# Gathered rows of a product's second factor transposed by DMA instead of TensorE, and features stored with a partition's rows adjacent

**Trace summary.** The page is one execution under the profiler, slowest core; times in us unless marked ns, Lnnn a source line. Parts: engine busy times, 40 slices in busy tenths (PEclk is TensorE's granted clock), DMA queues, the critical chain, the costliest instruction groups (busy, mean ns, idle before and its releaser), DMA issues.

```text
span 802.7 us, 10401 instructions
## 1 busy us (share of the span) xinstructions
PE 725.9 (90%) x3808; PEld 397.8 (50%) x3808; DVE 279.4 (35%) x722; ACT 227.0 (28%) x426; POOL 147.4 (18%) x133
## 2 busy tenths in 40 slices
PE   3899999989979699999999989789876798998898
PEld 2556554465535555554445456444444343444355
DVE  5777675044375533110011011511233435115601
ACT  4566632122056432111011023520323211112311
POOL 5699800000024250210010000240030000000000
PEclk9999979999989999999999989999898999999799
DMA  8355279997003940410220003269328001100001
GB/s 295 134 189 205 103 313 405 369 324 265 1 1 119 403 135 1 158 60 33 64 78 26 27 27 158 79 226 396 125 72 314 1 1 29 77 1 7 1 1 53
DMA packets 33400, 105.84 MB, mean 132 GB/s; under 512 B 6104, under 2 KB 15216, under 8 KB 30032
## 3 DMA queue, kind: packets, MB, share of 16 engines
q1 hardware_dynamic: 27984, 82.35, 28.1%
q0 software_dynamic: 5376, 22.94, 8.3%
HBM read 75.12 MB, written 46.93 MB: 152 GB/s over the span
## 4 chain that ended last, share of the span: by engine, by line
PE 79%; DVE 9%; ACT 6%; DMA 3%; issue 2%; POOL 1%; DVEq 0%; ACTq 0%; POOLq 0%
PE ps L1401 21%; PE ps L1654 21%; PE ps L1358 6%; PE ps L1556 5%; PE ps L1314 4%; PE ps L1726 4%; PE ps L1354 3%; PE ps L1746 2%; PE ps L1509 2%; PE ps L1321 2%; PE ps L1387 2%; PE ps L1639 1%; ACT mid L817 1%; DMA big<-adj_unit,perm 1%; ACT mid L698 1%
## 5 line engine op out<-in xcount | busy, mean ns | idle before, releaser
L1401 PE MATMUL ps<-big,mid 128*128 128x512 f16 (+1 forms) x768 | 178.0, 391 | 7.4 <-DVE mid L967 2.6
L1654 PE MATMUL ps<-big 128*128 (+1 forms) x768 | 167.4, 379 | 2.4 <-DVE big L1224 2.0
L1401 PEld LDWEIGHTS ps<-big,mid 128*128 128x128 f16 (+1 forms) x768 | 76.3, 100 | 101.6 <-issue 22.0
L1654 PEld LDWEIGHTS ps<-big 128*128 (+1 forms) x768 | 74.7, 98 | 91.2 <-issue 2.9
L682 ACT ACTIVATE mid<-ps 128x512 f32<-128x512 f32 (+2 forms) x53 | 30.0, 590 | 245.3 <-PE ps L1654 137.7
L1321 PE MATMUL ps<-ident,ones 128*128 128x512 f16 x224 | 57.5, 400 | 0.4 <-DVE big L1126 0.4
L1556 PE MATMUL ps<-mid,big 128*128 128x512 f32 (+1 forms) x84 | 44.7, 638 | 10.1 <-ACT big L784 8.8
L1358 PE MATMUL ps<-mid 128*128 128x512 f32 x96 | 51.6, 620 | 0.0
L987 DVE SCALAR_TENSOR_TENSOR big<-ps,big 128x512 f16<-128x512 f32 x64 | 41.8, 686 | 25.3 <-ACT big L718 25.3
L577 POOL TENSOR_TENSOR mid<-mid 128x2048 f32<-128x2048 f32 x11 | 49.8, 4525 | 0.0
L1224 DVE COPY big<-ps 128x1024 f16<-128x1024 f16 x16 | 10.4, 687 | 103.6 <-PE ps L1639 103.3
(11 more groups left out here) (209 smaller groups left out, 806.5 us busy)
## 6 DMA issues: line engine op xcount, KB each, us to landing
adjT_part<-big SPq DMA_DIRECT2D x8, 2048.0 KB, 22.1
big<-adjT_part SPq DMA_DIRECT2D x8, 2048.0 KB, 13.2
mid<-in_adj SPq DMA_DIRECT2D x12, 1024.0 KB, 4.8
res<-in_adj SPq DMA_DIRECT2D x4, 1024.0 KB, 4.8
a1T_rows<-mid SPq DMA_DIRECT2D x8, 512.0 KB, 2.6
a_rows<-big SPq DMA_DIRECT2D x8, 512.0 KB, 2.6
x_nat<-in_x SPq DMA_DIRECT2D x4, 256.0 KB, 4.0
features<-mid SPq DMA_DIRECT2D x1, 1024.0 KB, 26.6
```

What stands on the lines that cost most here:

```text
L1401: ins = T.matmul(ps[:, q, :], xx[:, k, :], atp[j][:, k, q * 512:(q + 1) * 512], start=start and n == 0, stop=stop and n == len(pairs) - 1, ...
L1654: ins = T.matmul(ps[:, bk.bank(f"sel0_{c}_{half}"), :], sel_b[c % 3][jb][:, k, :], sel_l[jl][:, k, half * 512:(half + 1) * 512], start=sta ...
```

**Old kernel.**

| what | value |
|---|---|
| time, median of 3 runs | 804.83 us |
| the profiled execution: its time, its span | 804.47 us, 802.7 us |
| mean granted TensorE clock | 0.957 |
| busy share PE, PEld, DVE, ACT, POOL | 90%, 50%, 35%, 28%, 18% |
| the chain that ended last: PE, DVE, ACT, DMA | 79%, 9%, 6%, 3% |
| transposes of B on TensorE (L1639) | 256, 216 to 230 ns each, from 273.8 to 424.9 us |

**Computes.**

```python
def _augment(A):
    I = jnp.eye(n)
    Aa = A + I
    return Aa @ Aa * (1.0 - I)

def _topk_pool(x, A, p):
    score = jnp.tanh(x @ p / jnp.linalg.norm(p))
    vals, perm = jax.lax.top_k(score, k)         # k = n / 2
    return x[perm] * vals[:, None], A[perm][:, perm], perm

for i in range(1, DEPTH + 1):
    A2 = _augment(A)
    x, A, perm = _topk_pool(x, A2, pool_w[i - 1])
    x = _bn(jax.nn.relu(_gcn(x, A, conv_w[i], conv_b[i])), bn_g[i], bn_b[i])
```

**Change tried.** TensorE's transposes of B and the copies out of PSUM on ScalarE and VectorE go; SyncE issues two DMA transposes a tile (SBUF to SBUF) once both parts have been gathered, into the same tiles. The first tile of B is gathered ahead of the L tiles. The level-0 features are stored so that a partition's 16 rows are adjacent in DRAM, and their gather uses a second index `perm_row`, made by 16 more small matmuls from `row_hot`.

```diff
+        row_hot = view(mid, 49.25, [16, 8], F16)
-        index16 = sb("index16", [P, 16], F16)
+        index16 = sb("index16", [P, 2, 16], F16)
+        perm_row = sb("perm_row", [P, 8], I32)
...
-                sp.dma_start(pay_dram[l].rearrange("(t p) d -> p t d", p=P), scratch(l)[2][:, 0:TL[l], :])\
+                rows = "(p t) d -> p t d" if l == 0 else "(t p) d -> p t d"
+                sp.dma_start(pay_dram[l].rearrange(rows, p=P), scratch(l)[2][:, 0:TL[l], :])\
                     .then_inc(sem("pay_out"), 16)
             def rows_out(l):
                 for c in range(TL[l]):
+                    if l == 1 and c + 3 < 8:
+                        turned_rows(c + 3)
                     sp.wait_ge(*at("unit", l, c + 1))
...
+            def turned_rows(c):
+                sp.wait_ge(sem(f"b_in{c % 2}"), 32 * (c // 2 + 1))
+                if c >= 3:
+                    for half in range(2):
+                        bk.wait_full(sp, f"sel0_{c - 3}_{half}")
+                for j in range(2):
+                    sp.dma_start_transpose(sel_b[c % 3][j], b_ring[c % 2][j]).then_inc(sem(f"b_turned{c % 3}"), 16)
+
             pay_out(0)
+            for c in range(3):
+                turned_rows(c)
             rows_out(1)
...
+                if l == 0:
+                    bk.wait_read(pool, "perm_row")
+                    place = perm_row
                 for t in range(TL[l + 1]):
-                    gather(scratch(l)[3][:, t, :], pay_dram[l], perm[l][:, t:t + 1].bitcast(U32), sem("xs_in"))
+                    gather(scratch(l)[3][:, t, :], pay_dram[l], place[:, t:t + 1].bitcast(U32), sem("xs_in"))
...
             def gather_b0(c):
                 if c >= 2:
-                    bk.wait_full(pool, f"selB0_{c - 2}", 3)
+                    pool.wait_ge(sem(f"b_turned{(c - 2) % 3}"), 32 * ((c - 2) // 3 + 1))
...
-            for rt in range(3):
+            gather_b0(0)
+            for rt in range(4):
                 gather_l0(rt)
-            gather_b0(0)
-            gather_l0(3)
             gather_b0(1)
...
+                if l == 0:
+                    V.tensor_tensor(row_hot, tile_hot,
+                                    index16[:, 1, :].unsqueeze(2).to_broadcast([P, m, nt]), ALU.mult)\
+                        .then_inc(sem("row_hot"), 1)
+                    dve.wait_ge(sem("row_hot"), 1)
...
+                if l == 0:
+                    bk.wait_full(dve, "perm_row")
+                    bk.read(V.tensor_copy(perm_row[:, :], aux("perm_row")[:, 0:8]), "perm_row")
...
+                if l == 0:
+                    bk.wait_free(pe, "perm_row")
+                    pe.wait_ge(sem("row_hot"), 1)
+                    for t in range(16):
+                        ins = T.matmul(aux("perm_row")[:, 0:8], lane_hot[:, t, :], row_hot[:, t, :],
+                                       start=(t == 0), stop=(t == 15))
+                    bk.filled(ins, "perm_row")
                 to_natural(f"pay{l}", lambda q: None, res[l], l)
...
             def sel_product(c, halves, ks=(0, 16)):
                 if ks[0] == 0:
-                    for q in range(4):
-                        bk.wait_read(pe, f"selB0_{c}", q)
+                    pe.wait_ge(sem(f"b_turned{c % 3}"), 32 * (c // 3 + 1))
```

More of the change, by code:

```diff
@@ L313, in plan_pool @@
             bk.plan(f"perm{l}", 1)
+            if l == 0:
+                bk.plan("perm_row", 1)
             bk.plan(f"pay{l}", QL[l])
@@ L319, in graph_stack_kernel @@
             bk.plan(f"selL0_{rt}", 4)
-        bk.plan("selB0_0", 4)
         for c in range(2):
@@ L324, in graph_stack_kernel @@
                 bk.plan(f"selL0_{rt}", 4)
-            bk.plan(f"selB0_{c + 1}", 4)
         for c in range(2):
@@ L328, in graph_stack_kernel @@
         for c in range(2, 8):
-            if c < 7:
-                bk.plan(f"selB0_{c + 1}", 4)
             for half in range(2):
@@ L561, in _ @@
                            allow_small_or_imprecise_dtypes=True).then_inc(sem("index_col"), 1)
-            nc.gpsimd.iota(index16[:, :], pattern=[[P, 16]], base=0, channel_multiplier=1,
+            nc.gpsimd.iota(index16[:, 0, :], pattern=[[P, 16]], base=0, channel_multiplier=1,
+                           allow_small_or_imprecise_dtypes=True).then_inc(sem("index_col"), 1)
+            nc.gpsimd.iota(index16[:, 1, :], pattern=[[1, 16]], base=0, channel_multiplier=16,
                            allow_small_or_imprecise_dtypes=True).then_inc(sem("index_col"), 1)
@@ L591, in gather_features @@
                 pool.wait_ge(*at("pay_out", l, 16))
+                place = perm[l]
+                if l == 0:
+                    bk.wait_read(pool, "perm_row")
+                    place = perm_row
                 for t in range(TL[l + 1]):
-                    gather(scratch(l)[3][:, t, :], pay_dram[l], perm[l][:, t:t + 1].bitcast(U32), sem("xs_in"))
+                    gather(scratch(l)[3][:, t, :], pay_dram[l], place[:, t:t + 1].bitcast(U32), sem("xs_in"))
             def unit_diag(l, c):
@@ L864, in sel_l0 @@
                         .then_inc(sem("sel_hi"), 1)
[L866 to L873, removed]
             def sel0_out(c, halves=range(2)):
@@ L881, in _ @@
                 sel_l0(rt)
-            sel_b0(0)
             act.wait_ge(*at("pay_out", 0, 16))
@@ L886, in _ @@
                     sel_l0(rt)
-                sel_b0(c + 1)
                 sel0_out(c, [0])
@@ L1162, in pooling @@
                 bk.wait_read(dve, f"scol{l}")
-                dve.wait_ge(sem("index_col"), 4)
+                dve.wait_ge(sem("index_col"), 5)
                 for t in range(TL[l]):
@@ L1198, in pooling @@
                 own.settle()
+                if l == 0:
[3 more added lines that the diff above has]
+                    dve.wait_ge(sem("row_hot"), 1)
                 V.tensor_tensor(tile_hot[:, 0:m, 0:nt], tile_hot[:, 0:m, 0:nt],
-                                index16[:, 0:m].unsqueeze(2).to_broadcast([P, m, nt]), ALU.mult)\
+                                index16[:, 0, 0:m].unsqueeze(2).to_broadcast([P, m, nt]), ALU.mult)\
                     .then_inc(sem("tile_hot"), 1)
@@ L1247, in _ @@
             for c in range(3, 8):
-                sel_b0(c)
                 add_rows(1, c - 2)
@@ L1325, in _ @@
             pe.wait_ge(sem("ones"), 3)
-            pe.wait_ge(sem("index_col"), 4)
+            pe.wait_ge(sem("index_col"), 5)
             for it in range(16):
@@ L1630, in sel_l0 @@
                     transposes(f"selL0_{rt}", q, lambda i: g_ring[rt % 3][:, (4 * q + i) * P:(4 * q + i + 1) * P], 4)
-            def sel_b0(c):
-                pe.wait_ge(sem(f"b_in{c % 2}"), 32 * (c // 2 + 1))
-                for q in range(4):
[L1635 to L1641, removed]
             def sel_product(c, halves, ks=(0, 16)):
                 if ks[0] == 0:
-                    for q in range(4):
-                        bk.wait_read(pe, f"selB0_{c}", q)
+                    pe.wait_ge(sem(f"b_turned{c % 3}"), 32 * (c // 3 + 1))
                     for half in halves:
```

**Outcome.** The edit cost 2.8% of the run time.

The kernel became slower: 826.62 us, the median of 4 runs (822.08 to 831.03), against 804.71 us; the ratio is 1.0284, 95% interval 1.0211 to 1.0356. The profiled execution took 829.43 us, its span is 827.7 us, its mean granted TensorE clock 0.936. Ratios in this text leave out runs over 1.5% above the fastest run of their kernel; that is one run, of 823.45 us, in the fifth experiment.

What follows compares the result with a forecast made beforehand. TensorE was taken as the bound from 277 us on, DMA ahead of that. 804.8 less 14.9 gained, plus 0.3 for the multiply and 4 for the transposes' DMA work, gave 794.2, say 794.5 us; range 787.5 to 803.

Steps and rivals of the forecast that it cites:

- The gain between products: Between product blocks, TensorE's transposes and the copies waited for go: 3.4 us second tile, 1.0 third, 8.95 last five.
- The 1.5 us that the prediction took for the first tile: Ahead of the first product: the other factor's VectorE pass, not the copies at 276.77, then releases it; 1.5 us gained.
- the price of the transposes as new DMA work: From about 259 us, in the full DMA stretch: 1 MB a tile, 5 to 10 us each, 4 us in the sum.
- the fourth gather: Gather of the other factor, issued at 260.60, landing at 270.33 us, bound by DMA; feels about 4 us of the transposes.
- The way to the other side: A pair of DMA transposes takes longer than a product, 22.5 us a tile from 262 us: 822 us; chance of slower 0.12.
- The multiply ahead of the permutation: One added VectorE multiply and its wait ahead of the permutation: 0.3 us.
- the gathers' order costs nothing: First 1 MB gather pair moves ahead of four gathers; three and that pair already preceded the fourth, so no cost.
- The features' store: Store of the features, 26.6 us to landing before; gets larger packets and gives a little back.

Runs made afterwards that it cites:

- the fifth experiment: The changed kernel with one more wait: SyncE issues the first DMA transpose only once the features' store has landed; 811.65 us, ratio 1.0102 to the kernel before.

**Why the prediction was wrong.**

The prediction was 794.5 us, a gain of 10.3 us; the kernel took 826.62 us, a loss of 22 us.

**The main cause.** The DMA transposes of the first tile run amid the gathers: three gathers of 1 MB are in flight when the first transpose is issued, and more are issued behind it. In that stretch, from 268 to 305 us, the DMA engines are busy (share 1.19) and move 136 GB/s in the mean, 43 at the lowest, where the kernel before moved 395. The first two transposes land 46.3 and 34.2 us after issue, where later ones take 4.6. The first product starts at 312.6 instead of 277.0 us, 35.6 us late; the products then win 11.7 us back, so the last one ends 23.9 us late (490.4 instead of 466.5). When waits kept the first two tiles' transposes and the gathers apart, with nothing else changed, every transpose landed in 4.3 to 5.0 us and the kernel took 800.05 us, ratio to before 0.9962 (0.9941 to 0.9984).

**The gain between products: right.** The prediction took 3.4 us for the second tile, 1.0 for the third and 8.95 for the last five, 13.4 us behind the first product's start, for TensorE's transposes and the copies they wait for. From the first to the last product matmul it is 177.4 us (312.58 to 490.00) instead of 189.1 (277.01 to 466.15), 11.7 us less. The first block of 24 matmuls took 7.00 instead of 5.34 us: TensorE had idled for 15.3 us ahead of it, and its granted clock was 0.50 (1.2 GHz) from 270 to 315 us. 13.4 less these 1.7 is 11.7. With only the last five tiles turned by DMA the products took 8.9 us less, about five times 1.79, though they began 2.8 us later (279.8), and the kernel took 797.21 us, 5.7 below the 802.92 of before. The 1.5 us that the prediction took for the first tile came in no run: turned by DMA, it was what the first product waited for, at 312.6 us, and at 278.7 with the waits that keep gathers away.

**The step that failed** is the price of the transposes as new DMA work: "I estimate 5 to 10 us a tile, of which the fourth gather feels about 4", which stands in the sum as 4 us. The price of a tile holds where no gather runs beside it: a tile's two transposes, 1 MB, take 6.7 us from the first issue to the last landing. What failed is the assumption that two kinds of transfers in one full stretch add up their work, and that only the fourth gather, of the other factor, feels it. The first tile's two transposes took 54.5 us (257.8 to 312.3). The fourth gather took 28.9 us instead of 9.7, where the prediction allowed about 4 us more, and even so it landed at 293.6; the first product waited for the second transpose, until 312.3. By the prediction's terms that product starts near 279.8 us (277.0 - 1.5 + 0.3 + 4). Adding up did hold where a later tile's transposes had two 1 MB gathers issued just behind the first of them: 7.7 to 13.1 us a transpose, all of it landed within 12.3 to 14.9 us, the kernel at 826.33 us in one run as without them. It failed again where three gathers stood ahead of such a tile's transposes and five more were issued behind: these took 32.5 and 34.4 us, 65 to 92 GB/s were moved, and the kernel went from 800.05 to 817.93 us. The mechanism inside the DMA engines isn't shown.

**The way to the other side** was seen, but with another reason: a tile's transposes slower than a product, 22.5 us a tile throughout, for 822 us. The time came near by chance. The later tiles' transposes take 6.7 us a tile and hide fully; the loss is made once, at the start.

**The smaller terms.** The multiply ahead of the permutation cost 0.3 us, as said. That the gathers' order costs nothing was slightly off, or one of the two changes made with it: with TensorE turning all tiles and order, layout and index as changed, the first product came 1.3 us later, counted from the permutation, and the kernel took 804.9 against 802.92 us (ratio 1.0018, 1.0001 to 1.0035). The features' store landed in 11.3 us instead of 26.6, which no wait of the chain used. Whether its place ahead of the transposes on the same queue adds to the loss stays open: with the transposes held until it had landed, the kernel took 811.65 us (805.73 to 816.51, and 823.45 in a fourth run), but by then fewer gathers were left as well. How the loss depends on the number of gathers, their bytes or the moment of their issue stays open too; the number in flight alone doesn't tell it, as 43 GB/s were moved with two or three gathers in flight and 258 with four or five.

The Trainium skill, page "DMA: Bandwidth & Descriptors", section "Rules for kernel authors", says that a transpose next to ordinary DMAs needs nothing, beside a rule on keeping two transposing streams apart for the data's sake. For the data that may stand; for time this case's traces disagree where several gathers are in flight (800.05 us apart, 826.62 us together). The page "Advanced Engine Details and Errata" of the Trainium skill, section "X-Bar Transpose (TRN2)", has such transposes as fast as regular DMAs, at an expected 350 to 400 GB/s. Here, SBUF to SBUF with nothing beside them, the trace shows 208 to 214 GB/s, where gathers and a store moved 395 in the kernel before.

**What to carry to other kernels.**

Moving transposes from TensorE to DMA pays where the DMA engines are nearly idle and each has a product's time to hide in (8.9 us for five tiles here); in a stretch with a full DMA share, don't add up bytes, but keep the transposes out of it, by a wait (800.05 us) or by leaving those tiles on TensorE (797.21 us, the lowest median measured, though the intervals of the two overlap). Read the DMA share together with the GB/s beside it: a share over 1 at 43 GB/s is a fault, at 395 GB/s it is a limit.

**What the runs showed of the hardware.**

- DMA transposes of 128x2048 fp16, SBUF to SBUF, land in 4.3 to 5.3 us with no gather beside them, in 7.7 to 13.1 us with two 1 MB gathers issued just behind the first, and in up to 46.3 us with gathers both ahead of them and behind; SyncE's own time to issue one went from 1.5 to 3.2 us up to 25.1 us.
- Where the DMA engines were busy and moved little, an 8 KB gather packet took up to 7.7 us (median 0.31) and a 256-byte transpose packet 145 ns in the mean (268 to 283 us), against 22 ns from 355 us on.
- The time scattered more with this loss: 822.08 to 831.03 us in 4 runs of the changed kernel, 800.12 to 805.38 in 33 runs of the kernel before.
- Storing each partition's 16 feature rows adjacent (8 KB packets instead of 512 B) went with a landing of the 1 MB store after 10.6 us instead of 26.6, with TensorE turning all tiles; the order of the gathers beside it was changed in the same kernel.
